# A metaformer layer with its loops over groups and units written out in full

## What was changed

The three places that made a hardware loop make a Python loop instead. Every slot is then a copy of its own in the program of every engine, no engine jumps, and z, u and g are Python integers, so that addresses, semaphore counts and the tests on them are constants.

```diff
         def schedule(eng, slot):
             def run(first, last, on):
-                with eng.Fori(first, last) as z:
+                for z in range(first, last):
                     slot(z, on)
...
-            with eng.Fori(4, GROUPS - 1) as g:
+            for g in range(4, GROUPS - 1):
                 slot(g * GU, "LNPQRABDCE", s=g - 1)
                 slot(g * GU + 1, "LNPQRABDCE", q=g - 1)
...
             load(0)
-            with sp.Fori(1, LOAD_LEAD) as u:
+            for u in range(1, LOAD_LEAD):
                 load(u)
```

## What the kernel has to compute

```python
def reference(x, Wr, Wqkv, Wo, projW, projb, W1, b1, W2, b2):
    xw = windows(ln(x))                                  # 1152 windows of 256 tokens
    logits = sigmoid(einsum('blc,ch->blh', xw, Wr))      # 6 heads
    I, vals = first token + top_k(logits of the rest, 63)
    Xg = xw[I]
    Q, K, V = split(einsum('beki,eij->bekj', Xg, Wqkv))
    attn = softmax(Q @ K.T / 4) @ V * vals
    x = x + scatter_add(I, attn @ Wo) @ projW.T + projb
    return x + q(q(relu(q(ln(x)) @ W1 + b1)) @ W2 + b2)  # fp8 operands, fp16 sums
```

## The kernel as it stood

| | |
|---|---|
| median of 3 runs | 6750.87 us (6690.13 to 6750.91) |
| the profiled execution | 6752.97 us, span 6750.8 us |
| DVE busy | 5903.9 us (87%) |
| PE busy | 5629.6 us (83%) |
| POOL busy | 5460.3 us (81%) |
| ACT busy | 5058.9 us (75%) |
| mean granted TensorE clock | 0.965 |

### Profiler output for the unedited kernel

How to read it: one execution, slowest core, us unless ns; L and a number is a source line. 1 busy time by engine, 2 the same in 40 slices (tenths; PEclk the granted TensorE clock), 3 DMA queues, 4 the chain that set the end, 5 groups by cost and what they waited for, 6 DMA issues and landing times. The chain is left out here.

```text
span 6750.8 us, 219104 instructions
## 1 busy us (share of the span) xinstructions
PE 5629.6 (83%) x60782; PEld 4411.8 (65%) x60782; DVE 5903.9 (87%) x14767; ACT 5058.9 (75%) x13108; POOL 5460.3 (81%) x5729
## 2 busy tenths in 40 slices
PE   4888888888888888888888888888888888888897
PEld 2666666666666666666666666666666666666665
DVE  3889888898888898888898888898888898888987
ACT  2777777777777777777777777777777777777787
POOL 8888888888888888888888888888888888888875
PEclk9999999999999999999999999999999999999999
DMA  2323223322322332323232223233223233222322
GB/s 56 93 88 91 90 87 90 90 90 90 90 87 90 89 90 89 90 88 91 88 91 90 89 88 92 87 91 90 88 89 90 88 91 91 87 90 89 92 81 67
DMA packets 520179, 593.72 MB, mean 88 GB/s; under 512 B 69072, under 2 KB 445104, under 8 KB 518864
## 3 DMA queue, kind: packets, MB, share of 16 engines
q1 hardware_dynamic: 518864, 577.85, 28.4%
HBM read 340.48 MB, written 116.79 MB: 68 GB/s over the span
## 5 line engine op out<-in xcount | busy, mean ns | idle before, releaser
L459 ACT ACTIVATE hq<-hb 128x512 fp8e5<-128x512 f16 x1728 | 1070.8, 622 | 676.8 <-DVE hb L644 676.8
L797 PE MATMUL bank<-sel,nx_u 128*102 128x384 f16 x4608 | 935.0, 350 | 720.9 <-DVE sel L630 468.0
L405 POOL TENSOR_TENSOR z<-y,b2q 128x384 f16<-128x384 f16 x576 | 524.0, 910 | 1022.5 <-ACT y L459 1022.3
L630 DVE TENSOR_TENSOR sel<-iota,pos_t 128x768 f16<-128x768 f16 x1152 | 1284.1, 1153 | 1.2
L797 PEld LDWEIGHTS bank<-sel,nx_u 128*102 128x102 f16 x4608 | 571.5, 134 | 978.9 <-issue 819.3
L413 POOL TENSOR_TENSOR rstd<-var,mhalf 128x8 f32<-128x8 f32 x603 | 996.1, 1652 | 12.9 <-DVE var L688 12.1
L759 PE MATMUL bank<-xg,bilin 102*102 102x128 f32 x6912 | 992.4, 280 | 0.7 <-ACT xg L459 0.7
L644 DVE TENSOR_SCALAR hb<-h,b1q 128x512 f16<-128x512 f16 x1728 | 975.9, 566 | 8.0 <-ACT h L459 8.0
L459 ACT ACTIVATE h<-bank 128x512 f16<-128x512 f32 x1728 | 972.4, 600 | 3.8 <-PE bank L786 0.7
L759 PEld LDWEIGHTS bank<-xg,bilin 102*102 102x102 f32 x6912 | 809.1, 169 | 65.8 <-issue 1.0
L459 ACT ACTIVATE gs<-bank 102x384 f32<-102x384 f32 x1152 | 571.1, 496 | 245.4 <-PE bank L759 245.4
(11 more groups left out here) (91 smaller groups left out, 13907.6 us busy)
## 6 DMA issues: line engine op xcount, KB each, us to landing
pos_b<-pos_scratch SPq DMA_DIRECT2D x1152, 192.0 KB, 3.4
nx_u<-nx SPq DMA_DIRECT2D x576, 204.0 KB, 2.2
xr<-in_x SPq DMA_DIRECT2D x1152, 96.0 KB, 2.4
out<-xr SPq DMA_DIRECT2D x1152, 96.0 KB, 2.2
pos_scratch<-posr SPq DMA_DIRECT2D x72, 48.0 KB, 1.7
w1f<-in_w_t SPq DMA_DIRECT2D x1, 144.0 KB
w2f<-in_w_t SPq DMA_DIRECT2D x1, 144.0 KB
iota<-in_iota SPq DMA_DIRECT2D x1, 96.0 KB
```

The costliest lines, as they stand in the source:

```text
L459: nc.scalar.activation(dst, src, ACT.Copy, saturate=False if dst.dtype == f8 else None).then_inc(done, 1)
L630: last = V.tensor_tensor(sel[:, w], iota[:].unsqueeze(1).broadcast_to([128, 2, KEEP, HEADS]), ranks.unsqueeze(2).broadcast_to([128, 2, KEE ...
L797: last = T.matmul(bank[k][0:CX, 0:HEADS * KEEP], nx_u[:, n % 2, 2 * k + n // 2, :], sel[:, k, n // 2].rearrange("p j h -> p (j h)"), start ...
```

## Measured

Change in run time: -10.8%.

The kernel with its loops written out takes 6006.47 us (median of 4 runs, 6003.04 to 6008.14) against 6749.47 us before (median of 4): the ratio of the two means is 0.8918, 95% interval [0.8869, 0.8966]. One of the four runs before took 6690.13 us, 60 us less than the other three, so a difference of a few tens of us between single runs is not clear of scatter.

A forecast was written before the change was run, and what follows sets the result against it. It took DVE to set the pace in the group loop, waiting once a slot for PE. 6751 - 262 (PE's jumps) - 40 (short loops) = 6449, a little less with register arithmetic: 6435 us, range 6330 to 6530.

The forecast's parts named there:

- The jump on PE: Head of the group loop: PE's instructions are brought in again at each jump; removing it saves 262 us over 67 passes.
- 3.9 us a pass: DVE's wait for PE: 4.71 us in a group's first slot less 0.80 us in an ordinary slot.
- 40 us for the short loops at both ends: Short loops at both ends: some 25 more jumps in less full slots, estimated at 40 us saved.
- Straight code brings no new stalls: Straight code seems brought in ahead of use; the opposing case, fetch latency showing, gives 7010 us (slower by over 1%: 0.03).
- instruction traffic would stay the same: Instruction queues: the loop's body is already brought in afresh each pass, so straight code should bring no more than 15.9 MB.
- Register arithmetic goes too, but DVE shows no gap for it; I count 0 to 50 us: Register arithmetic on the engines disappears; DVE shows no gap for it, so the gain counted is 0 to 50 us.

## Looking back

### Why the predicted gain was too small

The main cause of the gain is a change of order between DVE's two selections in a slot (comparisons that build the matrix for the gather of the kept tokens) and POOL's two subtracts (the first step of each norm), which hold each other up; PE's jump is the smaller part. With DVE's program alone written out, and every other engine still looping and jumping, the kernel took 6323.31 us, 426 us less than the 6749.79 us of the kernel before beside it, and an ordinary slot took 9.88 us in place of 10.80. With POOL's alone written out it took 6747.98 us, 2 us less. With PE's alone written out it took 6509.03 us, 243 us less than 6752.03, and ordinary slots stayed at 10.79 us. Added one after another, the steps make the 743 us of the whole change: DVE 426, then SP, POOL and ACT together 28 (6294.92 us with all but PE written out; as a difference of single runs that is not clear of scatter), then PE 288.

Point by point:

- **The jump on PE: right.** The prediction read the 3.55 us of idle time ahead of the gather's matmuls, at the head of each pass of the group loop, as the cost of PE's jump, and put it at 262 us. Measured with PE alone written out: 243 us, or 3.6 us for each of 67 passes, and the slot with the jump fell from 15.05 to 11.08 us; with the other engines written out already, PE's loops were worth 288 us. In the trace of the kernel before, PE's branch at the head of that loop takes 3.94 us in the median, the same branch on each of the other engines 0.06 us or less. The 3.55 us of idle time are not all of the price: the gather's matmuls behind them ran at a granted clock of 0.50, the level of 1.2 GHz, and took 2.77 us in place of 1.48. The prediction had that loss in its 3.9 us a pass, but did not name the clock. The Trainium skill, Runtime: NRT & Kernel Launch, section "Instruction fetch mechanics", says that a taken branch to code outside the part that is held makes the engine wait until that is fetched; the 3.5 us ahead of the matmuls, gone without the jump, agree.
- **40 us for the short loops at both ends: a second term that failed, worth next to nothing.** PE's 34 branches there take 0.21 us in the median, some 6 us in all, and the time outside the group loop is 578.6 us before and 578.4 after. The prediction gave this term no row.
- **Straight code brings no new stalls: right.** No idle time that ends in "issue" is left ahead of the gather's matmuls, and on PE as a whole 5.1 us of it are left, of 332.1. That instruction traffic would stay the same was a little off: it fell from 15.9 to 12.2 MB.
- **"Register arithmetic goes too, but DVE shows no gap for it; I count 0 to 50 us": the step that failed.** The prediction put what DVE would gain at next to nothing. DVE's program was worth 426 us. It was right that DVE showed no gap. But a busy engine was taken for one that works: 1284 us of DVE's 5904 busy us were the selections, 1.15 us each, although the same instruction on the same shapes took 0.54 us at both ends of the same trace. The rest reads as a wait inside the instruction: POOL's subtract ran first, then one selection, then the next subtract, then the other selection. In straight code both selections run first (1.01 us for the two, 2.28 before) and the subtract waits (1.89 us, 0.88 before). DVE gains 1.27 us in such a slot; 0.92 us of it reaches the slot, which falls from 10.80 to 9.88 us, because POOL then sets the pace, at 97% busy in the middle of the run (1944.5 of 2000 us). The Trainium skill, SBUF — State Buffer, section "Who interferes with whom", says that a VectorE instruction with two SBUF inputs contends with a GpSimd instruction that reads SBUF; the two lengths of the subtract, 0.88 and 0.88 + 1.01 us, agree.
- **That the order is cause and not by-product** was shown one way. With all loops kept and one wait added, so that POOL's subtract starts after both selections, the kernel took 6415.75 us, 336 us less than before, and an ordinary slot 10.13 us. That leaves 90 us of the 426; it fits that POOL starts 0.3 us late behind that wait, but no run shows it. The way back was not shown cleanly: with everything written out and the selections held behind the subtracts, the kernel took 7149.15 us, 1143 us more than without those two waits, but with an order that is not that of before, with 0.93 us of idle time on DVE in a slot of its timeline, and with a mean granted clock of 0.934.
- **What in DVE's program decides stays open.** Written out, DVE has neither its jumps nor the 8368 register instructions that the trace before shows on it, and 7078 semaphore instructions in place of 5815; the runs do not take these apart. The time of its jumps is not what was gained: its 101 branches take 0.06 us each. Register arithmetic as such does not force the slow order: the short loops at both ends of the kernel before have it, and the three full slots of the one just ahead of the group loop ran in the fast order. Only in the group loop, from its second slot on, was every first selection slow, 535 in a row.

### What to carry to other kernels

Compare the mean length of one instruction with its shortest in the same trace before reading a busy share as work: here the gap between the two, 0.6 us in each of two DVE instructions a slot, was time lost to POOL, and worth more than PE's jump. A change that leaves the arithmetic alone can still move which engine comes first, so price a busy engine by its shortest instances and give the other order as a case of its own. If a wait of one engine settles the order, try it alone: here it gave 336 of 743 us without writing out a loop.

### What the runs showed of the hardware that was not expected

The order of starts in the trace does not tell which of the two goes first. In the kernel before, 535 first selections that began some 0.11 us after POOL's subtract had to let it go first; in the kernel after, 347 that began 0.11 us after the subtract went first. The Trainium skill, SBUF — State Buffer, section "Who interferes with whom", says that the order of issue decides which of the two blocks. In these records, where both stand behind an earlier DVE instruction (the bias at L644, which ends 0.08 us after the selection's recorded start), the subtract starts first either way, so recorded starts and that rule together do not tell the outcome. What goes with the outcome is the instruction before it: in every such slot of both traces, POOL's residual add (L418) was about 1.02 us long where the selections then went first, and 0.92 us where POOL did (before 21 and 535 slots, after 347 and 17). That length is not an effect of the order behind it: with the loops kept and POOL made to wait for the selections, L418 stayed at 0.92 us in most slots though the selections went first in all. So the order seems settled one instruction earlier; what makes that difference of 0.1 us was not found.

Only PE's jump at the head of the group loop had a price of some size: its branch took 3.94 us in the median, against 0.04 to 0.06 us for the branch at the same place on each of the four others, and 0.21 us for PE's own branches in the short loops.
